# Placement matrices made by three engines instead of two, and scores that follow their maxima by 11 heads instead of 13

## The diff under test

The eight 0/1 matrices were made by ACT (four, ahead of its first stage) and GpSimd (four, in its `middle` stage). Now ACT makes matrices 0 and 1 ahead of the copy `turned` and matrix 2 behind it, VectorE makes 3 ahead of its second `apply` and 4 and 5 behind its first `spread_q`, and GpSimd makes 6 and 7. GpSimd's `pooled` (the sum of two weights and a bias) moves from step 5 to the start, behind its matrices, and `x_plus_bp` becomes a stage of its own at step 2. `middle` of the second sequence moves from step 2 to step 1, ahead of `spread_k` 1. LAG goes from 13 to 11, and TensorE turns a group's maxima at three steps after its last head instead of four. The step numbers of `PREP` and of the first sequence's tail stay as they are.

```diff
@@ -57,12 +57,14 @@
 GROUP = 4
 GROUPS_PER_SEQ = H // GROUP
 PROBS_RING = 16
-LAG = 13
-SEND_AFTER = (1, 2, 4)
+LAG = 11
+SEND_AFTER = (1, 2, 3)
 CHUNK = 2
 CHUNKS = PAIRS // CHUNK
 SPREAD_COLS = 2 * 3 * P
-SPREADS_BY_ACT = 4
+SPREADS_BY_ACT = range(0, 3)
+SPREADS_BY_DVE = range(3, 6)
+SPREADS_BY_POOL = range(6, 8)
 W1 = {"q": 0, "k": 128, "v": 256, "bv": 384, "bq": 512, "bk": 513, "bp": 514, "bc": 515}
@@ -85,9 +87,9 @@
-BESIDE = [("high", 1), ("spread_q", 1), ("spread_k", 1), ("middle", 1), ("v", 0), ("spread_q", 2), ("spread_k", 2), ("pooled", 0), ("consts", 0),
-          ("centre", 0), ("stack", 1), ("spread_q", 3), ("spread_k", 3), ("v", 1), ("centre", 1), ("lowrank", 0), ("scales", 0)]
-BESIDE_AT = (0, 0, 1, 2, 3, 4, 5, 5, 5, 6, 9, 8, 9, 11, 10, 12, 18)
+BESIDE = [("high", 1), ("spread_q", 1), ("middle", 1), ("spread_k", 1), ("v", 0), ("spread_q", 2), ("spread_k", 2), ("consts", 0),
+          ("centre", 0), ("stack", 1), ("spread_q", 3), ("spread_k", 3), ("v", 1), ("centre", 1), ("lowrank", 0), ("scales", 0), ("x_bp", 0)]
+BESIDE_AT = (0, 0, 1, 1, 3, 4, 5, 5, 6, 9, 8, 9, 11, 10, 12, 18, 2)
 PREP = [("fc_raw", 0), ("fc_raw", 1), ("proj_turn", 0), ("proj_turn", 1), ("centre_fc", 0), ("centre_fc", 1)]
 PREP_AT = (45.5, 49.0, 51.0, 52.0, 52.0, 53.5)
 TAIL0_AT = (31.5, 32.5, 33.5, 34, 36, 39, 41, 43, 44, 45, 47.5, 50.5, 53.5, 53.5, 55.5, 56.5, 57.5,
@@ -101,8 +103,8 @@
     last = N * H
     steps = [(None, None, [(name, n)]) for name, n in
-             [("warm_up", 0), ("stats", 0), ("apply", 0), ("fill", 2), ("turned", 0), ("stats", 1), ("qk", 0), ("apply", 1), ("fill", 2), ("high", 0),
-              ("middle", 0), ("turned", 1), ("spread_q", 0), ("spread_k", 0), ("qk", 1)]]
+             [("warm_up", 0), ("stats", 0), ("apply", 0), ("fill", 2), ("make_spread", 0), ("turned", 0), ("stats", 1), ("make_spread", 1), ("qk", 0), ("apply", 1), ("fill", 2),
+              ("high", 0), ("middle", 0), ("turned", 1), ("spread_q", 0), ("make_spread", 2), ("spread_k", 0), ("qk", 1), ("pooled", 0)]]
     core = last + LAG
     timed = [(BESIDE_AT, BESIDE), (PREP_AT, PREP), (TAIL0_AT, [(name, 0) for name in TAIL[1:]])]
     for s in range(core + len(PV_AFTER) + len(TAIL)):
@@ -261,7 +263,7 @@
         ln_var = {t: sem(f"ln_var_{t}") for t in norms}
         ln_rstd = {t: sem(f"ln_rstd_{t}") for t in norms}
         xn_done, xn_turned, xnT_done = sem("xn_done"), sem("xn_turned"), sem("xnT_done")
-        spread_base_in, spread_by_act, spread_by_pool = sem("spread_base_in"), sem("spread_by_act"), sem("spread_by_pool")
+        spread_base_in, spread_by_act, spread_by_dve, spread_by_pool = sem("spread_base_in"), sem("spread_by_act"), sem("spread_by_dve"), sem("spread_by_pool")
         spread_q_mm, spread_k_mm, q_first, q_spread, k_spread = sem("spread_q_mm"), sem("spread_k_mm"), sem("q_first"), sem("q_spread"), sem("k_spread")
         q_mm, k_mm, v_mm, v_done = sem("q_mm"), sem("k_mm"), sem("v_mm"), sem("v_done")
         part_hi, part_rest, part_mid, part_lo = sem("part_hi"), sem("part_rest"), sem("part_mid"), sem("part_lo")
@@ -424,7 +426,7 @@
                     pool.tensor_tensor(rstd[t][n][:, :], var_eps[t][n][:, :], half_pow[:, :], ALU.pow).then_inc(ln_rstd[t], 1)
                 return stage
-            def pooled():
+            def pooled(_):
                 pool.wait_ge(w2_in, 16)
                 pool.tensor_tensor(w2c("ffn"), w2c("ffn"), w2c("disha"), ALU.add).then_inc(pooled_done, 1)
@@ -452,7 +454,7 @@
                     pool.wait_ge(tern_signs, 2 * (HC + m))
                     pool.tensor_tensor(tern[:, m, :], tern_pos[:, m, :], tern_neg[:, m, :], ALU.subtract).then_inc(tern_done, 1)
-            def x_plus_bp():
+            def x_plus_bp(_):
                 for n in per_seq:
                     pool.wait_ge(x_in[n], 16)
@@ -474,32 +476,27 @@
                     pool.wait_ge(xn_done, TT)
                     ones_beside_v(n)
-            def make_spread():
-
-                pool.wait_ge(part_lo, 2)
-                pool.wait_ge(spread_base_in, 16)
-                for j in range(SPREADS_BY_ACT, PAIRS):
-                    pool.tensor_scalar(spread[:, j].rearrange("p a b c -> p (a b c)"), spread_base[:, 0:SPREAD_COLS], pair_mask(j), None,
-                                       ALU.mult).then_inc(spread_by_pool, 1)
+            def make_spread(i):
+
+                if i == 2:
+                    pool.wait_ge(part_lo, 2)
+                    pool.wait_ge(spread_base_in, 16)
+                    for j in SPREADS_BY_POOL:
+                        pool.tensor_scalar(spread[:, j].rearrange("p a b c -> p (a b c)"), spread_base[:, 0:SPREAD_COLS], pair_mask(j), None,
+                                           ALU.mult).then_inc(spread_by_pool, 1)
             def low_part(n):
-                if n == 0:
-                    make_spread()
-                else:
+                if n == 1:
                     for a in range(2):
                         pool.wait_ge(part_mid, 2 * n + a + 1)
                         pool.tensor_tensor(parts[n][:, a, 2, :], rest[n][:, a, :], parts[n][:, a, 1, :], ALU.subtract).then_inc(part_lo, 1)
-            def add_weights(_):
-                pooled()
-                x_plus_bp()
-
             def ternary_weights(_):
                 scales()
                 ternary()
-            run_plan(stages={"stats": inv_std("a0"), "apply": apply, "middle": low_part, "pooled": add_weights,
+            run_plan(stages={"stats": inv_std("a0"), "apply": apply, "middle": low_part, "make_spread": make_spread, "pooled": pooled, "x_bp": x_plus_bp,
                              "scales": ternary_weights, "x1": inv_std("f0"), "x2turn": x2turn})
         @block.scalar
@@ -509,10 +506,14 @@
             act.dma_start(w1_sb[:, :], w1).then_inc(w1_in, 16)
             act.wait_ge(consts_made, 2)
             nc.scalar.activation(table_probe[:, :], minus_one[:, :], ACT.Exp).then_inc(table_in, 1)
-            act.wait_ge(spread_base_in, 16)
-            for j in range(SPREADS_BY_ACT):
-                nc.scalar.activation(spread[:, j].rearrange("p a b c -> p (a b c)"), spread_base[:, 0:SPREAD_COLS], ACT.Copy,
-                                     scale=pair_mask(j)).then_inc(spread_by_act, 1)
+
+            def make_spread(i):
+
+                if i < 2:
+                    act.wait_ge(spread_base_in, 16)
+                    for j in SPREADS_BY_ACT[2:] if i else SPREADS_BY_ACT[0:2]:
+                        nc.scalar.activation(spread[:, j].rearrange("p a b c -> p (a b c)"), spread_base[:, 0:SPREAD_COLS], ACT.Copy,
+                                             scale=pair_mask(j)).then_inc(spread_by_act, 1)
             def consts(_):
@@ -614,7 +615,7 @@
                 return stage
             run_plan(core=core,
-                     stages={"turned": turned, "high": high_part, "middle": middle_part, "spread_q": spread_q, "spread_k": spread_k, "consts": consts, "centre": centre, "lowrank": lowrank, "fc_raw": fc_raw_stage,
+                     stages={"make_spread": make_spread, "turned": turned, "high": high_part, "middle": middle_part, "spread_q": spread_q, "spread_k": spread_k, "consts": consts, "centre": centre, "lowrank": lowrank, "fc_raw": fc_raw_stage,
                              "proj_turn": proj_turn, "centre_fc": centre_fc, "send_max": send_max, "yT": yT_copy, "x2turn": x2turn,
                              "elu": elu, "state": state, "y1turn": y1turn, "relu2_0": relu2(0), "relu2_1": relu2(1)})
@@ -657,6 +658,14 @@
                 for t in range(TT):
                     nc.vector.tensor_scalar(xn[n][:, t, :], x_sb[n][:, t, :], mv["a0"][n][:, t, 0:1], rstd["a0"][n][:, t:t + 1],
                                             ALU.subtract, ALU.mult).then_inc(xn_done, 1)
+
+            def make_spread(i):
+
+                if i > 0:
+                    dve.wait_ge(spread_base_in, 16)
+                    for j in SPREADS_BY_DVE[0:1] if i == 1 else SPREADS_BY_DVE[1:]:
+                        nc.vector.tensor_scalar(spread[:, j].rearrange("p a b c -> p (a b c)"), spread_base[:, 0:SPREAD_COLS], pair_mask(j), None,
+                                                ALU.mult).then_inc(spread_by_dve, 1)
             def high_part(n):
@@ -832,7 +841,8 @@
                                                    x3[n][:, t, :], ALU.mult, ALU.add).then_inc(x4_done, 1)
             run_plan(core=core,
-                     stages={"stats": stats_a0, "apply": apply, "high": high_part, "middle": low_part, "spread_q": spread_q, "v": v, "scales": scales,
+                     stages={"stats": stats_a0, "apply": apply, "make_spread": make_spread, "high": high_part, "middle": low_part,
+                             "spread_q": spread_q, "v": v, "scales": scales,
                              "round_max": round_max, "rest_max": rest_max, "yraw": yraw, "yscale": yscale,
                              "x1": x1_stage, "x2": x2_stage, "elu": elu, "state": state, "y1scale": y1scale, "x3": x3_stage,
```

(9 more changed lines are left out.)

## The program it belongs to

```python
x = x + attn0(layernorm(x))          # 16 heads of 8, softmax, 256 tokens, width 128
x = x + ffn0(layernorm(x))           # x @ weight.T + pooled(x) @ disha
x = x + linear_attn(layernorm(x))    # elu + 1 features, 16 heads
x = x + ffn1(layernorm(x))           # ternary weights, low-rank part, squared relu
# attn0:
att = jnp.einsum('nhsd,nhtd->nhst', q, k) * SCALE
att = jax.nn.softmax(att, axis=-1)
y = jnp.einsum('nhst,nhtd->nhsd', att, v)
```

## Where the time went without the edit

| quantity | value |
|---|---|
| time, median of 3 runs | 90.35 us (89.9 to 90.61) |
| profiled execution, its own time | 90.08 us |
| its span, slowest core | 88.5 us |
| spans of the 8 cores | 87.2 to 88.5 us |
| PE busy | 73.5 us (83%) |
| DVE busy | 58.4 us (66%) |
| ACT busy | 48.1 us (54%) |
| POOL (GpSimd) busy | 37.0 us (42%) |

### Profiler output for the unedited kernel

The page is one execution under the profiler, slowest core; times in us unless marked ns, Lnnn a source line. Parts: engine busy times, 40 slices in busy tenths (PEclk is TensorE's granted clock), DMA queues, the critical chain, the costliest instruction groups (busy, mean ns, idle before and its releaser), DMA issues.

```text
span 88.5 us, 2067 instructions; the slowest of 8 cores (87.2 to 88.5 us)
## 1 busy us (share of the span) xinstructions
PE 73.5 (83%) x540; PEld 46.7 (53%) x540; DVE 58.4 (66%) x182; ACT 48.1 (54%) x105; POOL 37.0 (42%) x54
## 2 busy tenths in 40 slices
PE   2996666991299859899999699999999699697980
PEld 1342534970256536555545256553679477495770
DVE  3856385798035657999887841562952998985770
ACT  0649557796042627966876666885434444512510
POOL 5954009999970000028999991306000324000000
PEclk9999999999555899999999999999999999999999
DMA  0999980324201890000000000000000000002001
GB/s 5 193 214 268 274 218 7 109 76 118 63 4 11 165 174 10 2 7 6 2 0 2 7 2 0 2 4 7 0 0 0 0 4 0 0 4 62 4 0 59
DMA packets 3451, 4.61 MB, mean 52 GB/s; under 512 B 376, under 2 KB 2712, under 8 KB 3432
## 3 DMA queue, kind: packets, MB, share of 16 engines
q1 hardware_dynamic: 3008, 3.95, 17.7%
q10 hardware_dynamic: 432, 0.53, 2.9%
HBM read 3.40 MB, written 1.05 MB: 50 GB/s over the span
## 4 chain that ended last, share of the span: by engine, by line
PE 62%; ACT 9%; DVE 8%; issue 7%; DMA 5%; POOL 4%; DVEq 1%; ACTq 1%; POOLq 0%
PE pv_bank L1014 10%; PE score_bank L974 9%; PE max_bank L962 8%; DMA spread_base<-spread_in 5%; PE score_bank L898 5%; ACT spread L514 3%; PE turn_max_bank L998 3%; PE max_bank L843 3%; POOL spread L482 2%; ACT k_stack L557 2%; PE max_bank L1119 2%; PE max_bank L1064 2%; POOL parts L492 1%; PE pv_bank L914 1%; ACT parts L524 1%
## 5 line engine op out<-in xcount | busy, mean ns | idle before, releaser
L703 DVE TENSOR_REDUCE neg_max<-max_bank 128x2 f32<-128x512 f32 x32 | 21.5, 687 | 8.7 <-PE max_bank L962 8.6
L585 ACT ACTIVATE probs<-score_bank 128x512 f32<-128x512 f32 x32 | 17.9, 590 | 6.6 <-PE score_bank L974 6.5
L962 PE MATMUL max_bank<-k_stack,q_stack 128*128 128x256 bf16 x64 | 14.7, 288 | 0.1
L974 PE MATMUL score_bank<-q_stack,k_stack 128*128 128x256 bf16 x64 | 13.5, 273 | 0.1
L482 POOL TENSOR_SCALAR spread<-spread_base 128x768 bf16<-128x768 bf16 x4 | 8.8, 2208 | 4.1 <-DVE parts L673 4.1
L1014 PE MATMUL pv_bank<-probs,v_hat 128*32 128x256 f32 x128 | 10.0, 390 | 0.2 <-issue 0.2
L962 PEld LDWEIGHTS max_bank<-k_stack,q_stack 128*128 128x128 bf16 x64 | 6.4, 102 | 5.5 <-issue 3.8
L1022 PE MATMUL max_bank<-blank 128*128 128x512 bf16 x22 | 7.1, 482 | 1.6 <-DVE blank L624 1.6
L974 PEld LDWEIGHTS score_bank<-q_stack,k_stack 128*128 128x128 bf16 x64 | 5.8, 98 | 2.2 <-issue 1.5
L898 PE MATMUL score_bank<-parts,spread 128*128 128x256 bf16 x36 | 6.2, 322 | 0.7 <-ACT k_stack L555 0.7
L424 POOL TENSOR_TENSOR rstd_f<-var_eps_f,half_pow 128x2 f32<-128x2 f32 x2 | 1.4, 712 | 12.0 <-DVE var_eps_f L644 12.0
(11 more groups left out here) (229 smaller groups left out, 152.4 us busy)
## 6 DMA issues: line engine op xcount, KB each, us to landing
w_sb<-w SPq DMA_DIRECT2D x1, 904.0 KB, 5.5
w_sb<-w SPq DMA_DIRECT2D x1, 512.0 KB, 6.9
qk_parts<-parts SPq DMA_DIRECT2D x2, 192.0 KB, 2.9
k_stack<-qk_parts SPq DMA_DIRECT2D x2, 192.0 KB, 4.7
q_stack<-qk_parts SPq DMA_DIRECT2D x2, 192.0 KB, 5.3
w_sb<-w ACTq DMA_DIRECT2D x1, 258.0 KB, 5.9
x_sb<-x SPq DMA_DIRECT2D x2, 128.0 KB, 3.3
xT_sb<-xT SPq DMA_DIRECT2D x1, 256.0 KB, 7.0
```

Source lines behind the costliest of these rows:

```text
L585: nc.scalar.activation(probs[:, e % PROBS_RING, :], score_bank[e % RING][:, :], ACT.Exp, scale=SCALE).then_inc(exp_done, 1)
L703: nc.vector.tensor_reduce(neg_max[:, m // GROUP, :, m % GROUP], max_bank[m % RING][:, :].rearrange("p (t s) -> p t s", t=TT), AX.X, ALU.ma ...
L962: return nc.tensor.matmul(out_cols, q_stack[n][:, j, tile_of(t)], k_stack[n][:, half, j, :], start=True, stop=True)
L974: return nc.tensor.matmul(score_bank[e % RING][:, tile_of(t, S)], k_stack[n][:, half, j, tile_of(t)], q_stack[n][:, j, :], start=True, sto ...
```

## Forecast, written ahead of the run

TensorE was taken as the bound from the first score on, its work fixed: 33.5 - 25 - 1.1 = 7.4 us, less 0.5 us for the tail, so 90.35 - 6.9 is about 83.5 us, range 81.3 to 86.8.

## On the chip

Run time went up by 2.9%.

The changed kernel takes 92.95 us (median of 4 runs, 92.72 to 95.14) against 90.23 us before: ratio 1.029, 95% interval 1.023 to 1.035. It is slower by 2.7 us, where 6.9 us less was forecast. Times here are medians of all runs, but some runs of a kernel are some per cent slower with a lower clock on part of the cores, as the one of 95.14 us, and ratios leave these out.

A forecast was written before the change was run, and what follows sets the result against it.

The forecast's parts named there:

- 1.1 us lost among the scores: Score stretch: two maximum steps, a V product and the low-rank product now stand behind the first score, some 1.1 us.
- The last term: First sequence's tail: it keeps its step numbers while scores end two steps sooner, so more lands in the final stretch; 0.5 us off.
- The early part: Before the scores: GpSimd's sum by about 18 us, the 3.52 us gap and low clock gone, first score 33.49 to 25 us.
- ACT's copy: Ahead of the q and k products: two matrices (2 x 0.85 us) leave the place before this copy, counted as 1.2 us.
- The risk named for it: VectorE's new matrices run while GpSimd writes its own; two such operations could hold VectorE 1 to 2 us.
- From there TensorE is the bound, and its work is fixed: From the first score on: TensorE, 15.64 us busy of 16, sets the time with the same products.
- The rival named: Scores: maximum rows queue behind large stack transfers, clock falls in the paired stretch; about 92 us; slower by over 1%: 0.03.

## Review

### Why the prediction was wrong

The forecast was 83.5 us, a gain of 6.9 us, and the kernel became 2.7 us slower (92.95 against 90.23 us). It was a sum of three terms: 8.5 us gained ahead of the first score, 1.1 us lost among the scores, 0.5 us lost behind them. On the slowest cores they measured 7.4 gained, 4.0 and 6.1 lost, by the medians of the eight cores 5.9 gained, 4.0 and 4.5 lost. The last term missed by most.

**The main cause is the plan's fixed step numbers behind the scores.** With scores that end two steps sooner, the second sequence's tail starts two steps sooner, but the first sequence's late stages and the weights' preparation stay at their numbers, so more of them stand between the second sequence's products. From the last PV product to the end took 25.8 us before and 31.9 us changed (slowest cores). With those steps alone moved by two (one stage by one), that stretch was 25.8 us again and the kernel took 89.36 us, 3.6 us less: 1.1% faster than before instead of 2.9% slower. Of what the end gave back, 1.2 us came back among the scores (medians of the eight cores). The prediction had seen this shift and priced it at 0.5 us; that term was mis-sized by a factor of seven even by the 3.6 us. What it missed is that such work costs nothing while it fills another engine's turn and its full length when it does not. The first sequence's projection, 1.95 us, had stood where TensorE waited for VectorE to scale y1. It moved ahead of the second sequence's fc product, left a wait of 1.36 us where it had been, and on the slowest core ran 3.48 us, with the granted clock at 0.53 (the 1.2 GHz level). TensorE had been busy only 2.1 us of the 3.8 us ahead of that fall. Five of eight cores kept a clock of 1.00 and had spans of 89.8 to 90.1 us, still longer than the 87.2 to 88.5 us of before, so the clock is the smaller part, about 1.2 us of the slowest core's 91.2. On such a core the stretch holds 2.6 us more of TensorE's work than before and 2.4 us more idle time.

**The early part was right in its mechanism and too large in its size.** The wait of 3.52 us for GpSimd's sum went, the low clock from 22 to 29 us went (0.54 to 1.00), and the first score came at 26.10 us where 25 was forecast and 33.49 measured before. But 33.49 us was the latest of the eight cores (32.2 to 33.5 us) and 26.10 us the earliest (26.1 to 27.0 us), so the gain is 5.9 us by medians, not 8.5. ACT's copy, of which 1.2 us was hoped, came 0.7 us sooner (9.03 to 8.33 us). The risk named for it, that VectorE's new matrices would be held by GpSimd's, did not come: they took 0.42 us each.

**"From there TensorE is the bound, and its work is fixed" failed.** From the first score to the last PV product took 33.2 us instead of 29.2 us. TensorE waited 3.8 us in six turns of the maxima for VectorE, waits that the kernel before does not have. Five are of about 0.5 us each: the turn one step sooner finds VectorE still at the second part of the maxima. TensorE was busy 15.64 us of 16 before the change, and nothing showed that VectorE, busy 14.48 of the same 16, was only just ahead; a product placed one step sooner made it the bound at those places. Putting the turn back removed these waits but brought one of 1.3 us for the maximum rows and one of 2.4 us behind a rounding held by GpSimd, and the kernel did not get faster (ratio 1.035 to the kernel before, instead of 1.029); the net price of the early turn is thus not settled.

**One wait was a collision that the shift in time brought about.** The sixth of those waits, 1.3 us, is behind VectorE's rounding of the last group's maxima, which took 2.10 us instead of 0.16 because GpSimd was in its 2.5 us subtraction for the ternary weights; before the change the rounding was past when that subtraction began. In the changed kernel the whole wait is 1.3 us, of which some 0.5 us is what the other turns wait too. In the variants the hold decides more: with late steps moved and the turn at four steps the rounding was held 3.21 us, TensorE waited 2.4 us, then on the slowest core ran at a clock of 0.50, and the time was that of before (ratio 1.001); with the ternary weights' stage two steps later as well, the rounding took 0.46 us and the time was 87.95 us, ratio 0.971. The same move in the kernel whose turn stood at three steps lengthened the hold to 3.25 us and TensorE's wait to 2.46 us, and the ratio rose from 0.989 to 1.021. Part of that rise is not the hold: the stage also has two sums on VectorE, and they made an earlier turn wait 1.38 us instead of 0.47.

The Trainium skill has this in SBUF — State Buffer, section "SBUF: two separate sides": VectorE and GpSimd share one pair of SBUF ports under an exclusive lock; a VectorE operation takes part in a two-port mode or with two SBUF inputs, and whoever comes second is blocked for the whole instruction. The traces agree for GpSimd's subtraction, beside which the rounding is held to its end in six traces of six, while the reduce from PSUM that overlaps its start keeps its 0.68 us. They differ in extent, and both ways: a rounding that began 0.7 us before the subtraction, during a one-input operation, was held through the rest of that and two more instructions, 3.2 us in all, and elsewhere the same rounding took 0.16 to 0.87 us beside GpSimd's one-input operations of 0.8 to 2.2 us and mostly ended before them. That the lock is the reason is thus likely and not shown; that the rounding ends with the subtraction is shown.

**The rival named was not what happened, though its 92 us is close to the 92.95 us measured; that is a coincidence.** It was that maximum rows queue behind the stack transfers and the clock falls among the scores. Rows queueing behind the stack transfers cost nothing in the changed kernel, and the clock stayed at 1.00 from the first score to the last PV product.

What stays open: even in the best variant (87.95 us) the first score at 24.96 us is 8.5 us ahead of before (7.4 us by the medians of the eight cores), and the time only 2.7 us. The score stretch is 33.5 us there instead of 29.2 us. Of these 4.3 us, 1.3 us are idle time (2.3 us instead of 1.0, with a wait of 1.4 us for the rows and one of 0.4 us for V in it), and 3.0 us are TensorE's own work: busy 31.3 us with 292 products where it was busy 28.2 us with 277. The forecast had put 1.1 us for work that moves behind the first score. Four heads took 3.7 to 3.9 us from turn to turn where they took 3.5, and why was not tried. The rest is the last stretch of the slowest core, 27.1 us at a granted clock of 0.91; on six of the eight cores it is the 25.7 to 25.8 us of before.

### What to carry to other kernels

Where stages hang on fixed step numbers, a change of the main loop's length must move everything that is timed against its end; compare the order of products behind the loop before and after, and look for work that filled a wait and no longer does. A gain at the front is only kept if each later meeting of engines is looked at anew: here a rounding on VectorE came 1.7 us sooner and a long GpSimd operation 3.7 us sooner, and the two met. An edit of a stage's step moves its part on every engine, so look at each of them. An engine at 90% beside one at 98% is not slack: placing a dependent product one step sooner can make it the bound.

### What the hardware showed beside it

- A `CAST` of 128x8 on VectorE, 0.16 us alone, took 2.10 to 3.25 us beside GpSimd's two `TENSOR_TENSOR` operations (2.5 us together, 128x512), always ending within 0.05 us of them. Beside GpSimd's `TENSOR_SCALAR` it took 0.16 to 0.87 us.
- VectorE's `TENSOR_SCALAR` of 128x768 in bfloat16 took 0.42 us where GpSimd was idle for its first half and 0.81 us for two beside GpSimd's own `TENSOR_SCALAR` of that size; GpSimd takes 2.20 us and ACT 0.88 us for the same matrix.
- Behind waits of TensorE of 2.4 to 2.7 us among the scores the granted clock fell to the 1.2 GHz level (0.50 to 0.56) on the slowest core of four variants. In one of them core 0 had the same wait of 2.4 us and kept a clock of 1.00. Behind the wait of 1.3 us of the changed kernel the clock stayed at 1.00.
